# A two-layer vision tower on eight cores: other order of the layer 1 values, of the size sums and of the output projection

## The chip, the cores and the metric

The kernel runs as one program on the 8 cores of one Trainium2 chip. Every core works on 4 of the 32 images and writes its own part of the output; the cores exchange nothing. The metric is the device time of the slowest core in microseconds (us), the median over runs.

## The reference, cut to what matters

```python
h = tok(x)                                   # patches @ W.T + b, class token, positions: (32, 37, 256)
h = layernorm(h + attn0(h))                  # 16 heads of 16
h = layernorm(h + moe(h))                    # 8 experts, top 2, capacity 13 per image and expert, weights We
h = layernorm(h + attn1(h))                  # 16 heads of 64, causal
h = layernorm(h + ffn1(h))                   # ternary weights, int8-like activations

# attn1
q, k, v = (einsum('ntc,hdc->nhtd', h, w) for w in (w_q, w_k, w_v))
a = softmax(mask(q k^T / 8));  y = (a v) as (n, t, 1024);  return y @ w_o

# ffn1: every weight matrix is first made ternary by the mean of its absolute values
weight_quant(w): s = 1 / clip(mean(|w|), 1e-5);  return clip(round(w * s), -1, 1) / s
h = square(relu(act_quant(x) @ wq_gate.T)) * (act_quant(x) @ wq_up.T);  return act_quant(h) @ wq_down.T
```

## The kernel before, in words

The 4 images of a core are 2 pairs (g = 0, 1) of 2 images. A pair lies on 101 partitions (37 tokens, a gap, 37 tokens), 256 features along the free dimension; transposed copies hold features on partitions. Each engine has one hand-written list of calls, and semaphores bind the lists together; nothing is planned at run time.

PSUM's eight banks are handed out by the table `FILLINGS`: each line names a product, its number and its bank or banks, in the order in which TensorE claims them. `claim` makes TensorE wait until the former holder of the bank has been read. So a claim can be a wait for a reader that has nothing to do with the product. One such case: the sum of the router's weights (`wr`, bank 1) is held until VectorE's `centre_wr` has read it, and the next holder of bank 1 is the output projection of layer 0 for the first pair (`y0`, 0), claimed in `residual0(0)`.

All loads are issued by SyncE at the start, in one list, the values' weights of layer 1 (`v1w`) eighth. The layer 1 values (`values1`) are made in three one-pass products: the input and the weights are each split in a rounded high part (`h2t_hi`, `v1w_hi`, type float32r, written by ScalarE) and a low remainder (`h2t_lo`, `v1w_lo`, a subtraction on VectorE), and high by high, high by low and low by high are summed. `values1(g, u)` handles pair g and half u of the 1,024 columns, 6 products of 512 columns. ScalarE's `keep_h2t` copies the transposed second normalisation (`h2_flip`) out of PSUM twice: whole and then rounded.

The mean absolute value of each of the three ternary weights comes from ScalarE (`size_sum`, two halves, each a column of `wabs`), a product with ones on TensorE (`sum_sizes`: `wsum`), and a division and a reciprocal on VectorE (`ternary_mean`, `ternary_inverse`). Then ScalarE scales and rounds the weights (`ternary_round`, two halves) and VectorE clips them (`ternary_keep`).

Layer 1's attention: `project1(f)`, f = 0 to 7, makes queries and keys for 16 heads in 8 pieces, each copied out by ScalarE (`keep_qk1`). Two blocks b of 8 heads follow: `masks(1, b)` and `scores1(b)`, VectorE's `row_max`, ScalarE's exponential, VectorE's `share_rows`, the transposition `p_flip(1, b)`, its copy to SBUF by ScalarE and VectorE (`keep_pt`, half each), `mix1(b)` (probabilities by values), its copy by both (`keep_o1t`), and the output projection `out1(m, start, stop)`, m for the half of the output features, with 8 steps of which 0 to 3 need block 0 and 4 to 7 block 1. `keep_y1t` adds the residual, `y1_flip` turns it back, and the third normalisation and the feed-forward part follow.

`keep_warm(n, bank)` is n products of 512 columns whose result nobody reads.

Of the kernel before, what the change touches and what calls it, by code (L numbers as in the profile page):

```python
# [10 lines left out]
ALU = mybir.AluOpType  # L11
ACT = mybir.ActivationFunctionType
AX = mybir.AxisListType
# [3 lines left out]
CORES, PAIRS = 8, 2  # L17
# [8 lines left out]
D = 256  # L26
# [18 lines left out]
WARM_Q = 4  # L45
WARM_NORM = 6
WARM_YS = 3
WARM_HT = 2
WARM_FFN = 9
WARM_ROUTE = 3  # L50
WARM_FLIP = (0, 2)
# [35 lines left out]
    ("gu", 4, 0), ("gu", 6, 7), ("gu", 5, 1), ("gu", 7, 2), ("hqt", 0, 3), ("hqt", 1, 4), ("down", 0, 1), ("hqt", 2, 5), ("hqt", 3, 0),  # L87
    ("down", 1, 7))
# [4 lines left out]
def vit_tower(nc, consts, xw, qk0w, v0w, o0w, we, qk1w, v1w, o1w, wg, wu, wd, out):  # L93
    ctx = ExitStack()
    with ctx:
        def sb(name, shape, dt=F32):
            return ctx.enter_context(nc.sbuf_tensor(name, shape, dt))
# [4 lines left out]
        def sem(name):  # L102
            return ctx.enter_context(nc.semaphore(name))
# [52 lines left out]
        up_q = wq[:, 1, :].rearrange("p (k n) -> p k n", k=KD)  # L156
        down_q = wq[:, 2, :].rearrange("p (k n) -> p k n", k=KF)
        wabs = sb("wabs", [128, 6])
        wmean = sb("wmean", [128, 3])
        winv = sb("winv", [128, 3])  # L160
        gu_sq = sb("gu_sq", [128, 1])
# [81 lines left out]
        w_in = {k: sem("in_" + k) for k in  # L243
                ["xw0", "xw1", "xw2", "xw3", "const", "q0", "k0", "v0", "o0", "we0", "we1", "we2", "we3", "qk1a", "qk1b", "v1", "o1", "gate", "up", "down"]}
        v1w_hi_ready, v1w_lo_ready = sem("v1w_hi_ready"), sem("v1w_lo_ready")
        whole_h2t, h2t_ready = sem("whole_h2t"), sem("h2t_ready")
        o1t_ready = sem("o1t_ready")
        nmax_ready, p_exp = [sem("nmax0_ready"), sem("nmax1_ready")], [sem("p0_exp"), sem("p1_exp")]
        psums_ready, pshare_ready, p_shared = sem("psums_ready"), sem("pshare_ready"), sem("p_shared")
# [5 lines left out]
        ones_ready, ones_b_ready = sem("ones_ready"), sem("ones_b_ready")  # L255
        tables_ready = sem("tables_ready")
        v0_ones = sem("v0_ones")
        wabs_ready, wmean_ready = sem("wabs_ready"), sem("wmean_ready")
        winv_ready, gu_sq_ready, gu_size_ready = sem("winv_ready"), sem("gu_sq_ready"), sem("gu_size_ready")
        wround, wclip, wq_ready = sem("wround"), sem("wclip"), sem("wq_ready")  # L260
# [24 lines left out]
        def bank_of(kind, n=0):  # L285
            return banks[BANKS_OF[kind, n][0]]
# [117 lines left out]
        def _(pe):  # L404
            def mm(o, l, r, first=True, last=True):
                return nc.tensor.matmul(o, l, r, start=first, stop=last)  # L406

            def mm_parts(o, l_hi, l_lo, r_hi, r_lo, first, last):

                mm(o, l_hi, r_hi, first, False)  # L410
                mm(o, l_hi, r_lo, False, False)
                return mm(o, l_lo, r_hi, False, last)

            def flip(ps, src, blocks, size=128, id_=None, step=GT):
                for i in range(blocks):
# [4 lines left out]
            def keep_warm(n, bank):  # L420

                for _ in range(n):
                    mm(bank[:, :].rearrange("p (r n) -> p r n", r=4), ones_b[:, :], ones_b[:, :].unsqueeze(1).to_broadcast([128, 4, 128]))
# [46 lines left out]
            def masks(layer, b):  # L470

                kind = f"s{layer}"
                claim(pe, kind, b)
                ps = half_banks(kind, b)
                for z in range(2):
                    mm(ps[:, z], ident_b[0:GT, 0:GT], mask_b[:, :].unsqueeze(1).to_broadcast([GT, 4 * PAIRS, S]), True, False)
# [13 lines left out]
            def scores1(b):  # L490

                pe.wait_ge(drained["qk1"], 4 * b + 4)
                for n in range(IMAGES):
                    for i in range(4):
                        for z in range(2):
                            r = slice(64 * z, 64 * z + 64)
                            q, k = q1[r, 4 * b + i, image(0, n)], k1[r, 4 * b + i, image(0, n)]
                            last = mm(tile_of("s1", b, z, i % 2, i // 2 * IMAGES + n, 1), q, k.unsqueeze(1), False, n == IMAGES - 1 and i > 1)
                last.then_inc(full["s1"], 1)
# [137 lines left out]
            def values1(g, u):  # L637
                ps = claim(pe, "v1", 2 * g + u)
                if u == 0:
                    pe.wait_ge(v1w_lo_ready, 2)  # L640
                    pe.wait_ge(h2t_ready, g + 1)
                c = slice(u * 512, (u + 1) * 512)
                for k in range(KD):
                    last = mm_parts(ps[0:GT, :], h2t_hi[g][:, k, :], h2t_lo[g][:, k, :], v1w_hi[:, k, c], v1w_lo[:, k, c],
                                    k == 0, k == KD - 1)
                last.then_inc(full["v1"], 1)

            def project1(f):
                ps = claim(pe, "qk1", f)
                pe.wait_ge(w_in["qk1a" if f < 4 else "qk1b"], 16)  # L650
                if f == 0:
                    pe.wait_ge(whole_h2t, PAIRS)
                for m in range(2):
                    for k in range(KD):
                        c = (2 * f + m) * 128
                        last = mm(ps[:, m * T:(m + 1) * T].rearrange("p (i s) -> p i s", s=S), qk1w_t[:, k, c:c + 128],
                                  packed(h2t[:, k, :]), k == 0, k == KD - 1)
                last.then_inc(full["qk1"], 1)
# [18 lines left out]
            def out1(m, start, stop):  # L677
                if start == 0:
                    claim(pe, "y1t", m)
                    pe.wait_ge(w_in["o1"], 16)  # L680
                pe.wait_ge(o1t_ready, 2 * (start // 4) + 2)
                ps = bank_of("y1t", m)[:, 0:T].rearrange("p (i s) -> p i s", s=S)
                for k in range(start, stop):
                    last = mm(ps, o1w_t[:, k, m * 128:(m + 1) * 128], packed(o1t[:, k, :]), k == 0, k == KO - 1)
                if stop == KO:
                    last.then_inc(full["y1t"], 1)
# [42 lines left out]
            def sum_sizes(i):  # L729

                ps = claim(pe, "wsum", i)
                pe.wait_ge(ones_ready, 1)
                pe.wait_ge(wabs_ready, 2 * i + 2)
                for half in range(2):
                    last = mm(ps[:, 0:1], ones[:, :], wabs[:, 2 * i + half:2 * i + half + 1], half == 0, half == 1)
                last.then_inc(full["wsum"], 1)

            pe.wait_ge(ones_b_ready, 2)
            warm_up()
# [39 lines left out]
            combine(1)  # L779
            h2_flip(0)  # L780
            sum_sizes(0)
            keep_warm(WARM_HT, bank_of("gt", 1))
            values1(0, 0)
            h2_flip(1)
            values1(0, 1)
            for f in range(4):
                project1(f)
            masks(1, 0)
            scores1(0)
            sum_sizes(1)  # L790
            for f in range(4, 8):
                project1(f)
            masks(1, 1)
            scores1(1)
            p_flip(1, 0)
            values1(1, 0)
            values1(1, 1)
            mix1(0)
            p_flip(1, 1)
            sum_sizes(2)  # L800
            out1(0, 0, 4)
            out1(1, 0, 4)
            mix1(1)
            out1(0, 4, KO)
            out1(1, 4, KO)
            y1_flip(0)
# [20 lines left out]
        def _(act):  # L827
            def copy(o, i, scale=1.0):
                return nc.scalar.activation(o, i, ACT.Copy, scale=scale)  # L829
# [50 lines left out]
            def keep_h2t(g):  # L880

                act.wait_ge(full["h2t"], g + 1)
                ps = rows(bank_of("h2t", g), KD)
                copy(h2t[:, :, tokens(g)], ps).then_inc(whole_h2t, 1)
                copy(h2t_hi[g][:, :, :], ps).then_inc(drained["h2t"], 1)

            def keep_qk1(f):
                act.wait_ge(full["qk1"], f + 1)
# [86 lines left out]
            exponentials(0, 1)  # L975
            keep_pt(0, 0)
            keep_pt(0, 1)
            keep_o0t(0)
            keep_o0t(1)
            v1w_high(0)  # L980
            keep_y0(0)
            keep_y0(1)
            keep_y0t(0)
# [34 lines left out]
            keep_pt(1, 0)  # L1018
            exponentials(1, 1)
            keep_v1(1, 0)  # L1020
            keep_v1(1, 1)
            ternary_round(1, 1)
            keep_o1t(0)
            keep_pt(1, 1)
            ternary_round(2, 0)
# [23 lines left out]
        def _(dve):  # L1049
# [162 lines left out]
            def keep_y1t(m):  # L1212

                dve.wait_ge(full["y1t"], m + 1)
                dve.wait_ge(whole_h2t, PAIRS)
                dve.wait_ge(rest_ready, 7)
                nc.vector.tensor_tensor(packed(y1t[:, m, :]), bank_of("y1t", m)[:, 0:T].rearrange("p (i s) -> p i s", s=S),
                                        packed(h2t[:, m, :]), ALU.add).then_inc(drained["y1t"], 1)
# [79 lines left out]
            def ternary_mean(i):  # L1298

                dve.wait_ge(full["wsum"], i + 1)  # L1300
                nc.vector.tensor_scalar(wmean[:, i:i + 1], bank_of("wsum", i)[:, 0:1], 1.0 / (D * FF), EPS, ALU.mult, ALU.max).then_inc(wmean_ready, 1)

            def ternary_inverse(i):
                dve.wait_ge(wmean_ready, i + 1)
# [42 lines left out]
            keep_pt(0, 0)  # L1347
            keep_v0(1)
            keep_pt(0, 1)
            normalise0(0)  # L1350
            normalise0(1)
            centre_wr()
            norm0_front(0)
            norm0_front(1)
            norm0_back(0)
# [22 lines left out]
            ternary_mean(1)  # L1378
            ternary_inverse(1)
            share_rows(0)  # L1380
            row_max(1, 1)
            keep_pt(1, 0)
            share_rows(1)
            gu_sizes()
            keep_o1t(0)
            keep_pt(1, 1)
            ternary_mean(2)
            ternary_inverse(2)
            ternary_keep(1)
            keep_o1t(1)  # L1390
            ternary_keep(2)
# [187 lines left out]
```

## Time and profile before

| what | value |
|---|---|
| median of 3 runs | 91.73 us (91.39 to 94.08) |
| profiled execution, its own time | 91.65 us |
| its span, slowest core (core 6) | 89.5 us (cores 89.0 to 89.5) |
| TensorE products busy | 74.0 us (83%) |
| VectorE busy | 49.8 us (56%) |
| ScalarE busy | 47.6 us (53%) |
| GpSimd busy | 13.9 us (15%) |

The profiled execution is 2.15 us longer than its span; that much lies around the first and last instruction. A timeline row gives start, length, engine, line, operation, operands, count, and in brackets the idle time ahead of it with what ended it. Lengths of products overlap each other: the spacing of their starts is what they cost in a stream. A float32 product stands as two instructions.

### The profile page before, as it was taken

The page shows a single profiled execution, that of the slowest core. Times are in us where ns is not written, and L with a number is a line of the kernel's source. Part 1 is how long each engine was busy: PE and PEld are TensorE (multiplying, and loading weights), DVE is VectorE, ACT ScalarE, POOL GpSimd, SP SyncE. Part 2 cuts the span into 40 slices and gives each one's busy share as a digit, 9 for nine tenths or more (in the row PEclk, how much of TensorE's full clock was granted, in tenths as well). Part 3 has the DMA queues.
Part 4 walks back from the last instruction along what each step waited for, and adds up shares of the span by engine and source line. Part 5 has one row for each costly group of instructions (what it writes and reads, how often), then busy time and mean ns, then how long its engine had stood idle before and what let it go on. Part 6 is the DMA issues. An engine that isn't in the chain of part 4 may idle for free.

```text
span 89.5 us, 2310 instructions; the slowest of 8 cores (89.0 to 89.5 us)
## 1 busy us (share of the span) xinstructions
PE 74.0 (83%) x932; PEld 57.4 (64%) x932; DVE 49.8 (56%) x138; ACT 47.6 (53%) x88; POOL 13.9 (15%) x41
## 2 busy tenths in 40 slices
PE   5968989976896969997999898999977969969500
PEld 5956878965765544564798897869966326447300
DVE  1340255885137678335171573886875874997740
ACT  6000010660376676389768578668930259997810
POOL 7940000000005000022000000000000258200360
PEclk9999999999999999999999999999999999999965
DMA  2889999999999999970000000000000000000003
GB/s 57 258 189 261 321 318 373 282 333 297 357 207 264 337 351 419 405 286 40 4 7 0 0 7 0 0 0 7 0 7 0 0 0 0 0 0 0 0 0 117
DMA packets 3689, 12.32 MB, mean 138 GB/s; under 512 B 352, under 2 KB 1504, under 8 KB 3040
## 3 DMA queue, kind: packets, MB, share of 16 engines
q1 hardware_dynamic: 3680, 12.19, 42.6%
q8 instruction: 7, 0.11, 0.5%
q14 instruction: 2, 0.02, 0.1%
HBM read 11.92 MB, written 0.26 MB: 136 GB/s over the span
## 4 chain that ended last, share of the span: by engine, by line
PE 53%; DVE 18%; DMA 9%; ACT 8%; issue 5%; SPq 3%; DVEq 0%
PE psum L406 46%; DMA cst<-in_consts 9%; PE psum L416 3%; PE psum L511 3%; SPq L381 2%; DVE p L1072 2%; DVE nmax L1070 2%; DVE hmax L1255 1%; DVE stats L1098 1%; SPq L384 1%; ACT v1w_hi L829 1%; DVE k_of L1059 1%; ACT space_xw L829 1%; DVE o L1094 1%; ACT space_qk L939 1%
## 5 line engine op out<-in xcount | busy, mean ns | idle before, releaser
L1430 POOL TENSOR_TENSOR rstd<-var_eps,mhalf 101x1 f32<-101x1 f32 x6 | 3.3, 554 | 64.1 <-DVE var_eps L1108 42.6
L406 PE MATMUL psum<-ones_b 128*128 128x512 bf16 x35 | 9.0, 379 | 0.0
L406 PE MATMUL psum<-h2t,space_qk 128*128 128x148 f32 x64 | 8.5, 288 | 0.0
L406 PEld LDWEIGHTS psum<-h2t,space_qk 128*128 128x128 f32 x64 | 8.2, 188 | 0.1
L925 ACT ACTIVATE ff_raw<-ff_raw,magic_t,winv 128x1024 f32<-128x1024 f32 x6 | 7.3, 1238 | 0.4 <-DVE winv L1305 0.4
L406 PE MATMUL psum<-space_xw 64*37 64x37 f32 (+1 forms) x152 | 5.6, 216 | 1.6 <-DMA space_xw<-in_xw 1.1
L406 PEld LDWEIGHTS psum<-space_xw 64*37 64x37 f32 (+1 forms) x152 | 4.6, 124 | 2.8 <-DMA space_xw<-in_xw 1.6
L919 ACT ACTIVATE wq<-ff_raw 128x1024 bf16<-128x1024 f32 x6 | 6.3, 1053 | 0.0
L1070 DVE TENSOR_REDUCE nmax<-psum 101x16 f32<-101x592 f32 x4 | 3.1, 771 | 5.7 <-PE psum L406 5.7
L829 ACT ACTIVATE q<-psum 128x296 f32<-128x296 f32 x1 | 0.4, 417 | 10.9 <-PE psum L406 10.9
L844 ACT ACTIVATE p<-p 101x592 f32<-101x592 f32 x4 | 2.8, 712 | 4.7 <-DVE p L1072 4.7
L406 PEld LDWEIGHTS psum<-ones_b 128*128 128x128 bf16 x35 | 3.3, 100 | 2.8 <-issue 0.4
L406 PE MATMUL psum<-o1t,space_vo 128*128 128x148 f32 x32 | 4.5, 293 | 0.6 <-DVE o1t L1148 0.6
L406 PE MATMUL psum<-we_raw,xs 128*32 128x256 f32 x64 | 4.1, 383 | 0.8 <-issue 0.8
L406 PEld LDWEIGHTS psum<-o1t,space_vo 128*128 128x128 f32 x32 | 4.1, 188 | 0.7 <-DVE o1t L1148 0.7
L406 PE MATMUL psum<-ones_b,few_ones 128*32 128x64 bf16 x72 | 3.5, 227 | 1.1 <-DVE ones_b L1322 1.1
L406 PE MATMUL psum<-wq,xqt 128*101 128x512 bf16 x16 | 3.8, 380 | 0.5 <-issue 0.5
L511 PE MATMUL psum<-cst,p 101*101 101x101 f32 x32 | 3.8, 261 | 0.5 <-ACT p L844 0.5
L1317 DVE TENSOR_SCALAR wq<-ff_raw 128x2048 bf16<-128x2048 f32 x3 | 3.7, 1217 | 0.8 <-ACT ff_raw L925 0.8
L406 PEld LDWEIGHTS psum<-ones_b,few_ones 128*32 128x32 bf16 x72 | 3.4, 121 | 1.1 <-DVE ones_b L1322 1.1
L829 ACT ACTIVATE space_xw<-psum 128x296 f32<-128x296 f32 x8 | 3.3, 413 | 1.3 <-PE psum L406 1.1
L949 ACT ACTIVATE lack<-psum,mv 101x256 f32<-101x256 f32 x2 | 0.9, 474 | 5.5 <-DVE mv L1227 5.5
(187 smaller groups left out, 166.0 us busy)
## 6 DMA issues: line engine op xcount, KB each, us to landing
we_raw<-in_we SPq DMA_DIRECT2D x4, 512.0 KB, 12.9
space_qk<-in_qk1w SPq DMA_DIRECT2D x2, 1024.0 KB, 23.0
space_vo<-in_v1w SPq DMA_DIRECT2D x1, 1024.0 KB, 10.3
ff_raw<-in_wg SPq DMA_DIRECT2D x1, 1024.0 KB, 17.4
ff_raw<-in_wu SPq DMA_DIRECT2D x1, 1024.0 KB, 23.3
ff_raw<-in_wd SPq DMA_DIRECT2D x1, 1024.0 KB, 25.1
space_vo<-in_o1w SPq DMA_DIRECT2D x1, 1024.0 KB, 25.8
space_w<-in_qk0w SPq DMA_DIRECT2D x2, 256.0 KB, 7.9
```

What stands on the lines that cost most here:

```text
L381: sp.dma_start(space_xw[:, c], blocks(xw, 128 * c.start, c.stop - c.start)).then_inc(w_in[f"xw{i}"], 16)
L406: return nc.tensor.matmul(o, l, r, start=first, stop=last)
L416: last = nc.tensor.transpose(ps[0:size, i * step:i * step + GT], src[:, i * size:(i + 1) * size], (ident if id_ is None else id_)[0:GT, 0:GT])
L511: last = nc.tensor.transpose(banks[BANKS_OF[kind, b][m // 4]][0:GT, m % 4 * GT:(m % 4 + 1) * GT], pairs_of[:, m, 0:GT], ident[0:GT, 0:GT])
L829: return nc.scalar.activation(o, i, ACT.Copy, scale=scale)
L844: nc.scalar.activation(p[b][:, :, 0:S], p[b][:, :, 0:S], ACT.Exp).then_inc(p_exp[layer], 1)
L919: nc.scalar.activation(wq[:, i, c], ff_raw[i][:, c], ACT.Abs, accum_out=wabs[:, 2 * i + half:2 * i + half + 1]).then_inc(wabs_ready, 1)
L925: nc.scalar.activation(x, x, ACT.Identity, scale=winv[:, i:i + 1], bias=magic_t[:, :]).then_inc(wround, 1)
L1070: nc.vector.tensor_reduce(nmax[b][:, :, :], half_banks(f"s{layer}", b), AX.X, ALU.max, negate=True).then_inc(nmax_ready[layer], 1)
L1072: nc.vector.tensor_tensor(score_rows(b), half_banks(f"s{layer}", b), nmax[b][:, :, :].unsqueeze(3).to_broadcast([GT, 2, 8, S]), ALU.add).t ...
L1317: nc.vector.tensor_scalar(wq[:, i, :], ff_raw[i][:, :], ROUND, 1.0, ALU.subtract, ALU.min).then_inc(wclip, 1)
L1430: nc.gpsimd.tensor_tensor(rstd[g][:, i:i + 1], var_eps[g][:, i:i + 1], mhalf[0:GT, :], ALU.pow).then_inc(ln_rstd, 1)
```

## The change

Seven edits, all in the order of work or in how a small result is made:

1. `keep_h2t` writes the high part first and the whole second. `values1(g, 0)` waits for the high part, runs its four products with it, waits for the low part and runs the other two. The two idle products (`WARM_HT`) ahead of it are gone.
2. `sum_sizes` is one product with two columns instead of two products with one; VectorE adds the two columns (`tensor_reduce` into `wsize`) ahead of the division.
3. `sum_sizes(1)` stands ahead of `scores1(0)` instead of behind it, and `sum_sizes(2)` ahead of `scores1(1)` instead of behind `p_flip(1, 1)`; its bank is 5 instead of 4. VectorE's `ternary_mean(2)` and `ternary_inverse(2)` move from behind `keep_pt(1, 1)` to behind `share_rows(0)`.
4. The output projection's first halves stand around the second mix: `out1(0, 0, 4)`, `mix1(1)`, `out1(1, 0, 4)`.
5. ScalarE: the first half of `v1w_high` stands ahead of both `keep_o0t` instead of behind them.
6. ScalarE: `ternary_round(1, 1)` stands ahead of `keep_v1(1, 1)`.
7. VectorE: `centre_wr` stands ahead of both `normalise0` instead of behind them.

```diff
-    ("pt1", 1, 2, 3), ("wsum", 2, 4), ("y1t", 0, 6), ("y1t", 1, 7), ("ot1", 1, 4, 5), ...
+    ... ("s1", 1, 2, 3), ("wsum", 2, 5), ("pt1", 0, 6, 7), ("v1", 2, 4), ("v1", 3, 5), ("ot1", 0, 0, 1),
+    ("pt1", 1, 2, 3), ("y1t", 0, 6), ("ot1", 1, 4, 5), ("y1t", 1, 7), ...
...
             def values1(g, u):
                 if u == 0:
                     pe.wait_ge(v1w_lo_ready, 2)
-                    pe.wait_ge(h2t_ready, g + 1)
+                    pe.wait_ge(h2t_hi_ready, g + 1)
                 for k in range(KD):
-                    last = mm_parts(ps[0:GT, :], h2t_hi[g][:, k, :], h2t_lo[g][:, k, :], v1w_hi[:, k, c], v1w_lo[:, k, c],
-                                    k == 0, k == KD - 1)
+                    mm(ps[0:GT, :], h2t_hi[g][:, k, :], v1w_hi[:, k, c], k == 0, False)
+                    mm(ps[0:GT, :], h2t_hi[g][:, k, :], v1w_lo[:, k, c], False, False)
+                if u == 0:
+                    pe.wait_ge(h2t_ready, g + 1)
+                for k in range(KD):
+                    last = mm(ps[0:GT, :], h2t_lo[g][:, k, :], v1w_hi[:, k, c], False, k == KD - 1)
...
             def sum_sizes(i):
-                for half in range(2):
-                    last = mm(ps[:, 0:1], ones[:, :], wabs[:, 2 * i + half:2 * i + half + 1], half == 0, half == 1)
-                last.then_inc(full["wsum"], 1)
+                mm(ps[:, 0:2], ones[:, :], wabs[:, 2 * i:2 * i + 2]).then_inc(full["wsum"], 1)
...  TensorE's list
             sum_sizes(0)
-            keep_warm(WARM_HT, bank_of("gt", 1))
             values1(0, 0)
...
             masks(1, 0)
+            sum_sizes(1)
             scores1(0)
-            sum_sizes(1)
             for f in range(4, 8):
                 project1(f)
             masks(1, 1)
+            sum_sizes(2)
             scores1(1)
             p_flip(1, 0)
             values1(1, 0)
             values1(1, 1)
             mix1(0)
             p_flip(1, 1)
-            sum_sizes(2)
             out1(0, 0, 4)
+            mix1(1)
             out1(1, 0, 4)
-            mix1(1)
             out1(0, 4, KO)
             out1(1, 4, KO)
...  ScalarE
-                copy(h2t[:, :, tokens(g)], ps).then_inc(whole_h2t, 1)
-                copy(h2t_hi[g][:, :, :], ps).then_inc(drained["h2t"], 1)
+                copy(h2t_hi[g][:, :, :], ps).then_inc(h2t_hi_ready, 1)
+                copy(h2t[:, :, tokens(g)], ps).then_inc(drained["h2t"], 1)
...
             keep_pt(0, 1)
+            v1w_high(0)
             keep_o0t(0)
             keep_o0t(1)
-            v1w_high(0)
...
             keep_v1(1, 0)
+            ternary_round(1, 1)
             keep_v1(1, 1)
-            ternary_round(1, 1)
...  VectorE
             def ternary_mean(i):
-                nc.vector.tensor_scalar(wmean[:, i:i + 1], bank_of("wsum", i)[:, 0:1], 1.0 / (D * FF), EPS, ALU.mult, ALU.max).then_inc(wmean_ready, 1)
+                nc.vector.tensor_reduce(wsize[:, i:i + 1], bank_of("wsum", i)[:, 0:2], AX.X, ALU.add).then_inc(wsize_ready, 1)
+                dve.wait_ge(wsize_ready, i + 1)
+                nc.vector.tensor_scalar(wmean[:, i:i + 1], wsize[:, i:i + 1], 1.0 / (D * FF), EPS, ALU.mult, ALU.max).then_inc(wmean_ready, 1)
...
             keep_pt(0, 1)
+            centre_wr()
             normalise0(0)
             normalise0(1)
-            centre_wr()
...
             share_rows(0)
+            ternary_mean(2)
+            ternary_inverse(2)
             row_max(1, 1)
...
             keep_pt(1, 1)
-            ternary_mean(2)
-            ternary_inverse(2)
             ternary_keep(1)
```

## Rows read from the trace of the kernel before

**Rows 1.** Page, 40 slices: TensorE's granted clock in tenths of full speed.
```profile
PEclk9999999999999999999999999999999999999965
```
**Rows 2.** Timeline, TensorE: start, us, engine, line, operation, count, [idle ahead <- releaser].
```profile
22.68 0.68 PE L406 MATMUL psum<-cst,h0t 128*101 128x128 f32 x4 [1.11 <-DVE wr_even L1127]
...
24.06 1.94 PE L406 MATMUL psum<-space_w,o0t 128*101 128x256 f32 x8
```
**Rows 3.** Timeline, VectorE, around the first normalisation.
```profile
21.14 0.26 DVE L1092 RECIPROCAL rsum<-psum 101x16 f32<-101x16 f32 x1 [1.05 <-PE psum L406]
...
22.40 0.23 DVE L1127 SCALAR_TENSOR_TENSOR wr_even<-psum,cst 128x8 f32<-128x8 f32 x2
25.78 0.43 DVE L1098 BATCH_NORM_STATS2 stats<-y 101x6 f32<-101x256 f32 x1 [3.15 <-ACT y L829]
```
**Rows 4.** Timeline, ScalarE, the same stretch.
```profile
23.57 0.34 ACT L829 ACTIVATE o0t<-psum 128x202 f32<-128x202 f32 x1 [3.55 <-PE psum L416]
...
24.42 1.05 ACT L829 ACTIVATE v1w_hi<-space_vo 128x1024 fp32r<-128x1024 f32 x1
25.37 0.38 ACT L829 ACTIVATE y<-psum 101x256 f32<-101x256 f32 x1
```
**Rows 5.** SyncE's issue of the values' weights, and DMA issues: us to landing.
```profile
5.84 0.72 SPq L388 DMA_DIRECT2D space_vo<-in_v1w  x1
...
space_vo<-in_v1w SPq DMA_DIRECT2D x1, 1024.0 KB, 10.3
```
**Rows 6.** Timeline, TensorE, ahead of the layer 1 values.
```profile
40.07 0.53 PE L406 MATMUL psum<-wabs,ones 128*128 128x1 f32 x4
...
41.52 0.45 PE L406 MATMUL psum<-v1w_hi,h2t_hi 128*101 128x512 f32 x1 [0.47 <-DVE h2t_lo L1137]
```
**Rows 7.** Timeline, ScalarE, the same stretch.
```profile
40.27 0.34 ACT L829 ACTIVATE h2t<-psum 128x202 f32<-128x202 f32 x1 [0.28 <-PE psum L406]
40.51 0.33 ACT L829 ACTIVATE h2t_hi<-psum 128x202 fp32r<-128x202 f32 x1
```
**Rows 8.** Timeline, VectorE: the low part of the input.
```profile
41.01 0.37 DVE L1137 TENSOR_TENSOR h2t_lo<-h2t,h2t_hi 128x202 fp32r<-128x202 f32 x1
```
**Rows 9.** Timeline, GpSimd, the same stretch.
```profile
40.97 0.55 POOL L1430 TENSOR_TENSOR rstd<-var_eps,mhalf 101x1 f32<-101x1 f32 x1 [2.34 <-DVE var_eps L1108]
```
**Rows 10.** Timeline, TensorE, scores of both blocks and the second projections.
```profile
49.46 0.80 PE L406 MATMUL psum<-space_xw 64*37 64x37 f32 x64 [0.25 <-ACT space_xw L829]
50.19 0.61 PE L406 MATMUL psum<-wabs,ones 128*128 128x1 f32 x4
50.66 4.27 PE L406 MATMUL psum<-h2t,space_qk 128*128 128x148 f32 x32
...
55.44 0.80 PE L406 MATMUL psum<-space_xw 64*37 64x37 f32 x64 [0.24 <-ACT space_xw L829]
```
**Rows 11.** Timeline, VectorE: the second mean. ScalarE: the seventh projection's copy.
```profile
51.81 0.15 DVE L1301 TENSOR_SCALAR wmean<-psum 128x1 f32<-128x1 f32 x1
...
54.31 0.41 ACT L829 ACTIVATE space_xw<-psum 128x296 f32<-128x296 f32 x1
```
**Rows 12.** Timeline, TensorE, from the third sum to the output projection's end.
```profile
61.72 0.53 PE L406 MATMUL psum<-wabs,ones 128*128 128x1 f32 x4
62.13 2.25 PE L406 MATMUL psum<-o1t,space_vo 128*128 128x148 f32 x16
64.31 1.16 PE L406 MATMUL psum<-pt,space_w 37*64 37x37 f32 x64
66.08 2.28 PE L406 MATMUL psum<-o1t,space_vo 128*128 128x148 f32 x16 [0.60 <-DVE o1t L1148]
```
**Rows 13.** Timeline, ScalarE: the third weight's rounding.
```profile
62.80 2.38 ACT L925 ACTIVATE ff_raw<-ff_raw,magic_t,winv 128x1024 f32<-128x1024 f32 x2 [0.37 <-DVE winv L1305]
```
**Rows 14.** Timeline, VectorE: the second weight's clipping.
```profile
62.68 1.21 DVE L1317 TENSOR_SCALAR wq<-ff_raw 128x2048 bf16<-128x2048 f32 x1
63.92 0.69 DVE L1319 TENSOR_SCALAR wq<-wq 128x2048 bf16<-128x2048 bf16 x1
```

More of the change, by code:

```diff
@@ L47 @@
 WARM_YS = 3
-WARM_HT = 2
 WARM_FFN = 9
@@ L158, in vit_tower @@
         wabs = sb("wabs", [128, 6])
+        wsize = sb("wsize", [128, 3])
         wmean = sb("wmean", [128, 3])
@@ L245, in vit_tower @@
         v1w_hi_ready, v1w_lo_ready = sem("v1w_hi_ready"), sem("v1w_lo_ready")
-        whole_h2t, h2t_ready = sem("whole_h2t"), sem("h2t_ready")
+        h2t_hi_ready, h2t_ready = sem("h2t_hi_ready"), sem("h2t_ready")
         o1t_ready = sem("o1t_ready")
@@ L257, in vit_tower @@
         v0_ones = sem("v0_ones")
+        wsize_ready = sem("wsize_ready")
         wabs_ready, wmean_ready = sem("wabs_ready"), sem("wmean_ready")
@@ L406, in mm @@
                 return nc.tensor.matmul(o, l, r, start=first, stop=last)
[L408 to L412, printed above, removed]
             def flip(ps, src, blocks, size=128, id_=None, step=GT):
@@ L651, in project1 @@
                 if f == 0:
-                    pe.wait_ge(whole_h2t, PAIRS)
+                    pe.wait_ge(drained["h2t"], PAIRS)
                 for m in range(2):
@@ L1214, in keep_y1t @@
                 dve.wait_ge(full["y1t"], m + 1)
-                dve.wait_ge(whole_h2t, PAIRS)
+                dve.wait_ge(drained["h2t"], PAIRS)
                 dve.wait_ge(rest_ready, 7)
```

4 rows, old and new, of the table FILLINGS are left out of this document.

## The prediction

> **What bounds the kernel now.** I read the page first, then the chain of waits, then the timelines of TensorE, ScalarE and VectorE from 19 us to 69 us, and last the DMA issues. TensorE is busy 83% of the span and its granted clock stays in the full level until the last two slices [rows 1]: what is saved is idle time and products of TensorE, or another engine's work that it waits for. Four stalls lie in the stretch that the change touches. TensorE waits 1.11 us for `wr_even` [rows 2]; 0.47 us for the low part of the input [rows 6]; some tenths for the last projection's copy ahead of each `scores1` [rows 10]; and 0.60 us for the copy of the second mix [rows 12]. Off TensorE, ScalarE does `v1w_high` just ahead of the copy of `y0` for which VectorE waits [rows 3, 4].
>
> **Edit 7, `centre_wr`.** Bank 1 passes from `wr` to `y0`, so the residual product waits for two tiny VectorE instructions that stand last, at 22.40. VectorE had been idle 1.05 us ahead of its first reciprocal at 21.14, so from about 20.1; there the two (0.23 us) fit and delay nothing [rows 3]. TensorE then begins the residual at 22.68 - 1.11 = 21.57, and the output projection of layer 0 at 24.06 - 1.11 = 22.95 [rows 2]. The next possible waits: VectorE's second normalisation ended where `wr_even` began, 22.4 to 22.5, and the flip that needs it would start some 0.25 us before 22.95. It just holds. Gain 1.11 us, at worst 1.0.
>
> **Edit 5, `v1w_high`.** The projection's 8 instructions take 1.94 us [rows 2], so the first pair's `y0` is full about 1.1 us after their start, now 25.15; ScalarE reads it at 25.37, because `v1w_high` runs 24.42 to 25.47 [rows 4]. About 0.2 us are lost there. Moved, it runs in ScalarE's idle 3.55 us ahead of 23.57 [rows 4], if its weights are in: issued at 5.84, landed 10.3 us later, 16.1 [rows 5]. It ends near 21.1, before the first `o0t` copy is due at 23.57 - 1.11 = 22.46. Gain 0.2 us (0.1 to 0.3). VectorE's statistics, which waited 3.15 us for `y` [rows 3], start 1.3 us earlier, and GpSimd and the router follow. The expert stage keeps its length; its weights land far ahead. **First term 1.3 us.**
>
> **Edit 1, values from the high part.** ScalarE's first copy runs at 40.27 for 0.34 us, the second from 40.51 to 40.84 [rows 7]. With the high part first, the values can start about 0.14 us after 40.6 (the distance from 41.38, the end of `h2t_lo`, to 41.52 now): 40.74, if TensorE is free. `sum_sizes(0)` begins at 40.07 and the idle products that followed it are gone [rows 6]. Gain 41.52 - 40.74 = 0.78 us. Next late is the low part. VectorE's chain ahead of it gets the added reduce. No row has one of two columns; below, the 0.15 us of the mean's own read of PSUM [rows 11] is the nearest, above, 0.26 us for 16 columns [rows 3]. I take 0.15 plus 0.03 for the hand-over: `h2t_lo` runs 41.19 to 41.56 instead of 41.01 to 41.38 [rows 8] and its products may start at 41.70. The four high products, 0.23 us apart, occupy TensorE until 41.7. The two meet; at the upper price 0.1 us is lost. Here a rule can be weighed. `h2t_lo` reads two inputs in SBUF and ran its 0.37 us inside GpSimd's `rstd`, 40.97 to 41.52 [rows 8, 9]. The Trainium skill ("SBUF — State Buffer", "Who interferes with whom") says that a VectorE instruction with two SBUF inputs contends with a GpSimd one that reads SBUF, and that the later one waits for all of the earlier; by that the term would be some 0.45 us. The overlap in the rows shows no such block, so I keep 41.56; the other case is rival D. The removed idle products cost nothing: TensorE's gap stays about 0.4 us, as now, at full clock. ScalarE's `keep_h2t(1)` ends by about 43.5, before the projections are due at 44.0. **Second term 0.78 us.**
>
> **Edits 2 and 3, sums ahead of scores.** The second sum stands between `scores1(0)` and the projections and costs 50.66 - 50.19 = 0.47 us [rows 10]. One product costs half, 0.23 us (0.2 to 0.47), and stands where TensorE waits for ScalarE's last copy; its size sums were done by then. So TensorE gets the 0.47 us. `project1(6)` needs bank 0, which this sum holds until `ternary_mean(1)`: ready now at 51.81 + 0.15 - 49.46 = 2.50 us after `scores1(0)` starts [rows 10, 11], then 2.68; TensorE arrives 0.73 + 2.06 = 2.79 after it (the scores' 50.19 - 49.46, and two of four projections, half of 4.27 less its tail). A stall of at most 0.15 us. What is late next is ScalarE: its copies of the seventh and eighth projections follow `size_sum(2, 1)`. The seventh started at 54.31 [rows 11], 4.85 after `scores1(0)`; the eighth can follow 0.37 later and takes 0.42, so `scores1(1)` starts at about 5.68 instead of 5.98 (55.44 - 49.46) [rows 10]. ScalarE takes back 0.17 of the 0.47, and covers the possible stall. The third sum fits in the same wait. **Third term 0.3 us** (0.1 to 0.47).
>
> **Edits 3, 4 and 6, around the second mix.** Count from `scores1(1)`. Now the third sum starts at 6.28, costs 62.13 - 61.72 = 0.41, the 16 first-half products 2.18, the mix starts at 8.87 and the second half at 10.64, after a stall [rows 12]. Then: `out1(0, 0, 4)` from 6.28 to 7.37; mix to 8.46; `out1(1, 0, 4)` to 9.55. The mix's results are full near 8.6 (its row's 1.16 us and the hand-over after 7.37). ScalarE: without the wait of 0.37 for `winv` the third weight's two roundings start at 62.43, 6.97 after, and take 2.38 [rows 13]: to 9.3; the copy of the mix (0.41, as [rows 11]) to 9.65. Roundings do not yield, so the new stall is 9.65 + 0.05 against 9.55, some 0.13 us. VectorE: clipping takes 1.2 + 0.7 us [rows 14] from 7.0 and its copy ends at 9.4, sooner. Second half at 9.68. **Fourth term 10.64 - 9.68 = 0.96 us** (0.7 to 1.1). Edit 6 puts a 1.2 us rounding ahead of `keep_v1(1, 1)`, which only `mix1(1)` waits for, two microseconds later: nothing, and it frees ScalarE for the first mix's copy. Behind the output projection VectorE has the third weight's clipping, 1.9 us from 9.4 to 11.3; the last projection result comes at 12.0. Covered; if it were late by its whole slack of 0.7 us, nothing would show.
>
> **Sum.** 1.3 + 0.78 + 0.3 + 0.96 = 3.34 us. The stages behind 68 us keep their lengths. The profiled execution's 91.65 us becomes 88.3; against the median 91.73 it is 88.4. I say **88.3**.
>
> **Rivals.**
> - *A. One term is given back.* Each edit moves work to a spot where the next wait lies 0.0 to 0.2 us behind; a sum at its upper price (0.24 us, three times partly exposed), the flip's input late, or a different meeting of ScalarE's long roundings (1.2 us each) with the copy of the mix. Costs 0.6 to 1.5 us: 88.9 to 89.8. For it: the slack is thin at four places. Against it: each is bounded by a row.
> - *B. Two terms are lost.* The stall ahead of the second half is as long as now because a rounding starts just before the mix is full (one rounding is 1.2 us), and the first term is cut to the 0.2 us by another holder of a bank. Gain 1.3 to 1.7 us: 90.0 to 90.5. Against: the claims read one by one show no other holder.
> - *C. Slower.* ScalarE works in order; `v1w_high(0)` now stands ahead of `keep_o0t`, so a late landing of the values' weights holds the output projection of layer 0. It decides from a landing of 22.46 - 1.05 = 21.4 us; the whole gain is gone at 24.7, and the time is 93.6 at 26.5. The weights landed at 16.1 in this trace [rows 5], five microseconds of slack. Loads issued later in the same list land later than that, so a disturbed order could do it; I see no sign.
> - *D. The low part waits for GpSimd.* `rstd` keeps its place until 41.52, `h2t_lo` runs after it, to 41.89, and the low products start at 42.03 instead of 41.70: 0.33 us lost, 88.7 us. For it only the rule named above; against it the overlap [rows 8, 9].
> - *E. The first wait isn't for `wr_even`*: then 1.1 us are missing, 89.4.
>
> **How the numbers follow.** Chances: forecast 88.3 with its own bounds (87.9 to 88.8) 0.61; D 0.03; A 0.20; E 0.02; B 0.08; C 0.04; some faster outcome below 87.9 (ScalarE or VectorE overlapping better than I allow) 0.02. The range 87.8 to 89.5 holds the forecast and most of A. This kernel's measurement tells about 2% from no change, here 1.83 us: faster by over 2% means below 89.9. That takes in the forecast, A, D, E and the first tail: 0.88; within 2%: 0.09; slower: 0.03.
>
> **What would show it.** Right: no idle of TensorE behind `wr_even`, the residual 1.1 us earlier; `v1w_high` near 20 us; the values starting 0.14 us after the high part's copy with no gap between their fourth and fifth product; both sums inside the waits ahead of the scores; 0.1 to 0.2 us of idle ahead of the second half of the output projection. Wrong: a gap inside the values, TensorE waiting for `wmean` ahead of the seventh projection, or ScalarE's roundings still running at the end of the mix by more than 0.5 us.

## The result, and the profile after

The changed kernel takes 87.96 us (median of 6 runs, 87.82 to 88.23), the kernel before 91.67 us beside it. The ratio is 0.9609, 95% interval 0.9581 to 0.9636, so 3.6 us or 3.9% faster. Forecast were 88.3 us and a range of 87.8 to 89.5. Some runs fall into a slower state with a lower clock; ratios here and below use the other runs alone.

The page after, its busy times and clock; the span is 85.9 us, 3.6 less:

```profile
span 85.9 us, 2297 instructions; the slowest of 8 cores (85.2 to 85.9 us)
PE 72.6 (85%) x924; PEld 57.2 (67%) x924; DVE 49.5 (58%) x141; ACT 47.4 (55%) x88; POOL 13.9 (16%) x41
PEclk9999999999999999999999999999999999999985
```

TensorE's busy time fell by 1.4 us only; the rest of the gain was idle. Spans also hold the landing of the first loads and of the output, which differ from run to run: the first mix starts at 19.48 in the trace before and at 19.84 after, and the end behind the last VectorE row is 0.38 us shorter after. The two cancel here by chance. So I compare distances between starts on TensorE's timeline, the median over the eight cores. They repeat to 0.05 us from core to core, while whole times of one kernel spread by a per cent. The first column alone is wider: a core sits near one of two values 0.08 us apart (3.38 and 3.46 in the changed kernel), so that its median moves between 3.38 and 3.46 from trace to trace of kernels that are alike there; like compared with like, its gain is 1.17:

| kernel | mix to projection of layer 0 | to first flip of `h2` | to values | to projections | to `scores1(0)` | to 5th projection | to `scores1(1)` | to `mix1(0)` | to `y1_flip` | sum |
|---|---|---|---|---|---|---|---|---|---|---|
| before | 4.59 | 15.60 | 1.88 | 3.25 | 4.69 | 1.20 | 4.78 | 4.40 | 9.01 | 49.39 |
| changed | 3.43 | 15.40 | 1.11 | 3.24 | 4.70 | 0.73 | 4.80 | 4.41 | 7.99 | 45.80 |

(The sum is of unrounded medians.) Term by term: 1.16 for `centre_wr`, 0.20 for `v1w_high`, 0.77 for the values, 0.45 for the sums ahead of the scores (0.47 and 0.02 given back), 1.02 around the second mix; 3.59 us in all, against 3.34 forecast.

TensorE's timeline after, layer 0; [rows 2] had the first of these at 22.68 with 1.11 us of idle:

```profile
19.84 2.08 PE L407 MATMUL psum<-v,pt 101*64 101x34 f32 x64
21.86 0.68 PE L407 MATMUL psum<-cst,h0t 128*101 128x128 f32 x4
...
23.25 1.94 PE L407 MATMUL psum<-space_w,o0t 128*101 128x256 f32 x8
```

The residual product follows the mix with no bracket: nothing is waited for. On VectorE and ScalarE the two moved pieces lie in what was idle time [rows 3, 4]:

```profile
20.37 0.23 DVE L1123 SCALAR_TENSOR_TENSOR wr_even<-psum,cst 128x8 f32<-128x8 f32 x2
21.50 0.26 DVE L1088 RECIPROCAL rsum<-psum 101x16 f32<-101x16 f32 x1 [0.90 <-PE psum L407]
```
```profile
20.28 1.05 ACT L825 ACTIVATE v1w_hi<-space_vo 128x1024 fp32r<-128x1024 f32 x1
22.76 0.34 ACT L825 ACTIVATE o0t<-psum 128x202 f32<-128x202 f32 x1 [1.44 <-PE psum L411]
```

The values after, TensorE, then ScalarE, VectorE and GpSimd; they answer to [rows 6, 7, 8, 9]:

```profile
39.07 0.30 PE L407 MATMUL psum<-wabs,ones 128*128 128x2 f32 x2
39.75 0.44 PE L407 MATMUL psum<-v1w_hi,h2t_hi 128*101 128x512 f32 x1 [0.38 <-ACT h2t_hi L825]
...
40.49 0.40 PE L407 MATMUL psum<-v1w_lo,h2t_hi 128*101 128x512 f32 x1
40.73 0.63 PE L407 MATMUL psum<-v1w_hi,h2t_lo 128*101 128x512 f32 x2
```
```profile
39.27 0.34 ACT L825 ACTIVATE h2t_hi<-psum 128x202 fp32r<-128x202 f32 x1 [0.28 <-PE psum L407]
```
```profile
39.74 0.15 DVE L1297 TENSOR_REDUCE wsize<-psum 128x1 f32<-128x2 f32 x1
...
40.20 0.35 DVE L1133 TENSOR_TENSOR h2t_lo<-h2t,h2t_hi 128x202 fp32r<-128x202 f32 x1
...
42.53 0.37 DVE L1133 TENSOR_TENSOR h2t_lo<-h2t,h2t_hi 128x202 fp32r<-128x202 f32 x1 [1.71 <-ACT h2t L825]
```
```profile
39.97 0.55 POOL L1428 TENSOR_TENSOR rstd<-var_eps,mhalf 101x1 f32<-101x1 f32 x1 [2.34 <-DVE var_eps L1104]
```

The first product starts 0.14 us after the end of the high part's copy (39.61), and the fifth 0.24 us after the fourth, as in a stream: the low part came in time. The reduce costs 0.15 us and shifts what follows by 0.19. `h2t_lo` started 0.23 us after GpSimd's `rstd` (39.97 to 40.52, though GpSimd's spans are rough) and ran beside it for 0.35 us; the second pair's, with GpSimd idle, took 0.37. So rival D, the block that the Trainium skill ("SBUF — State Buffer", "Who interferes with whom") would give, isn't seen: by that rule the low products would have started near 41.0, and they started at 40.73.

Around the second mix, TensorE and ScalarE after; they answer to [rows 12, 13]:

```profile
53.23 0.80 PE L407 MATMUL psum<-space_xw 64*37 64x37 f32 x64
...
59.52 1.22 PE L407 MATMUL psum<-o1t,space_vo 128*128 128x148 f32 x8
60.67 1.16 PE L407 MATMUL psum<-pt,space_w 37*64 37x37 f32 x64
61.76 3.37 PE L407 MATMUL psum<-o1t,space_vo 128*128 128x148 f32 x24
```
```profile
60.13 2.36 ACT L921 ACTIVATE ff_raw<-ff_raw,magic_t,winv 128x1024 f32<-128x1024 f32 x2
62.39 0.41 ACT L825 ACTIVATE o1t<-psum 128x296 f32<-128x296 f32 x1
```

The last 24 instructions, of which 8 belong to the first half, show no bracket. The second half is due about 62.87, and ScalarE's copy ends at 62.80. Read start by start, its first two instructions lie 0.21 us apart where the others lie 0.13 apart, on every core and in the repeat too: a stall of 0.08 us, which the merged row hides. It is absent in the run with `ternary_round(1, 1)` moved back, where this copy ends 0.5 us ahead of its use.

### The profile page after: what moved, and what is told of

Read it like the earlier page. It is cut to its first block, busy times and chain, and to the rows that moved or that the text cites. A ratio compares the mean times of both kernels' runs of the same rounds, so it can differ in the third digit from the quotient of the medians.

```text
span 85.9 us, 2297 instructions; the slowest of 8 cores (85.2 to 85.9 us)
## 1 busy us (share of the span) xinstructions
PE 72.6 (85%) x924; PEld 57.2 (67%) x924; DVE 49.5 (58%) x141; ACT 47.4 (55%) x88; POOL 13.9 (16%) x41
## 4 chain that ended last, share of the span: by engine, by line
PE 56%; DVE 15%; ACT 10%; DMA 9%; issue 5%; SPq 1%; DVEq 0%; ACTq 0%
PE psum L407 49%; DMA space_xw<-in_xw 9%; PE psum L411 3%; PE psum L506 3%; DVE p L1068 3%; DVE nmax L1066 3%; ACT space_xw L825 2%; ACT p L840 2%; DVE hmax L1251 1%; ACT wq L915 1%; ACT space_qk L935 1%; SPq L382 1%; DVE stats L1094 1%; DVE stats L1218 1%; DVE space_qk L1247 1%
## 5 line engine op out<-in xcount | busy, mean ns | idle before, releaser
L407 PE MATMUL psum<-ones_b 128*128 128x512 bf16 x33 | 8.4, 379 | 0.0
L506 PEld LDWEIGHTS psum<-cst,p 101*101 101x101 f32 x32 | 3.2, 168 | 0.7 <-issue 0.6
## 6 DMA issues: line engine op xcount, KB each, us to landing
ff_raw<-in_wg SPq DMA_DIRECT2D x1, 1024.0 KB, 16.5
```

The lines of the kernel that those rows point to most:

```text
L506: last = nc.tensor.transpose(banks[BANKS_OF[kind, b][m // 4]][0:GT, m % 4 * GT:(m % 4 + 1) * GT], pairs_of[:, m, 0:GT], ident[0:GT, 0:GT])
```

## The experiments

Theory: five waits of TensorE, each gone or shortened by its own edit, add up, and none hangs on the others except ScalarE's order around the mixes. Rivals: the moved work matters by its own length only; the idle products were what cost; ScalarE's order sets the end whatever TensorE does. Eight kernels each undo one edit, one does one edit alone, one repeats the changed kernel, two delay a load. The chips of these runs took 92.75, 92.09 and 92.22 us for the kernel before, so medians are to be read against these; ratios are to the kernel before on the same chip. Their intervals reach 0.002 to 0.008 to either side, 0.2 to 0.7 us, so the terms are read in the distances of the table's kind. Where a product changes its place, its line in `FILLINGS` goes with it; the cut diffs leave that out.

**`centre_wr` back** (undoes edit 7).

```diff
             keep_pt(0, 1)
-            centre_wr()
             normalise0(0)
             normalise0(1)
+            centre_wr()
```

> The changed kernel with centre_wr back behind both normalise0. My theory: the residual product of layer 0 waits for bank 1 again, as it did before; between the start of the first mix and of layer 0's output projection lie 4.58 us instead of 3.41, and the whole is 1.1 to 1.2 us slower than the changed kernel, about 89.1 us. Rival: the wait was put down to the wrong engine and the second normalisation would have held TensorE anyway; then at most 0.3 us slower, 88.2 us.

90.04 us, ratio 0.9744 (0.9666 to 0.9822). The first distance is 4.55 instead of 3.43 (1.12 us; 1.17 value by value), all others as in the changed kernel. TensorE:

```profile
23.25 0.68 PE L407 MATMUL psum<-cst,h0t 128*101 128x128 f32 x4 [1.11 <-DVE wr_even L1123]
```

The wait is back to the hundredth. The second normalisation did not hold TensorE anyway.

**`centre_wr` alone**, on the kernel before (the diff above, reversed).

> The kernel before with only centre_wr moved ahead of normalise0. Theory: 1.1 us faster than before, 90.6 us, ratio 0.988. Rival: without the other edits the gain is lost to v1w_high, which then stands on the chain with all of its 1 us: 91.4 us.

91.08 us beside 92.22, ratio 0.9874 (0.9817 to 0.9932), 1.1 us. The first distance is 3.42 instead of 4.59, all others are those of the kernel before. So two VectorE instructions of 0.23 us together, moved by two lines, are a third of the whole gain, and need none of the rest.

**`v1w_high(0)` back** (undoes edit 5).

```diff
-            v1w_high(0)
             keep_o0t(0)
             keep_o0t(1)
+            v1w_high(0)
```

> The changed kernel with v1w_high(0) back behind both keep_o0t. Theory: ScalarE's 1.05 us conversion then ends 0.2 us after y0 of the first pair is full, so 0.2 us slower, 88.2 us. Rival: all of its 0.94 us stood on the chain of waits before and comes back, 88.9 us.

88.92 us, ratio 0.9628 (0.9568 to 0.9687), which alone says nothing. The second distance is 15.60, as before the change, against 15.40: 0.20 us. Though the chain of waits gave that conversion 0.94 us, only its last 0.2 us held anybody, since `y0` was not full earlier. ScalarE:

```profile
23.48 1.05 ACT L825 ACTIVATE v1w_hi<-space_vo 128x1024 fp32r<-128x1024 f32 x1
24.43 0.38 ACT L825 ACTIVATE y<-psum 101x256 f32<-101x256 f32 x1
```

**Both parts awaited first** (undoes the order of edit 1, not the idle products).

```diff
                 if u == 0:
                     pe.wait_ge(v1w_lo_ready, 2)
                     pe.wait_ge(h2t_hi_ready, g + 1)
+                    pe.wait_ge(h2t_ready, g + 1)
...
-                if u == 0:
-                    pe.wait_ge(h2t_ready, g + 1)
-                for k in range(KD):
...  keep_h2t
-                copy(h2t_hi[g][:, :, :], ps).then_inc(h2t_hi_ready, 1)
-                copy(h2t[:, :, tokens(g)], ps).then_inc(drained["h2t"], 1)
+                copy(h2t[:, :, tokens(g)], ps).then_inc(h2t_hi_ready, 1)
+                copy(h2t_hi[g][:, :, :], ps).then_inc(drained["h2t"], 1)
```

> The changed kernel with the values waiting for both parts before their first product and the whole copied out before the high part; the idle products stay out. Theory: the start of the values goes back behind h2t_lo, which now also has the added reduce ahead of it: 0.9 us slower, 88.9 us. Rival: what paid was the removal of the two idle products; then within 0.1 us of the changed kernel, 88.0 us.

89.55 us, ratio 0.9667 (0.9599 to 0.9736). The distance from the flip to the values is 2.05 against 1.11: 0.94 us, more than the edit's 0.77, by the reduce that now stands ahead of `h2t_lo`. TensorE:

```profile
39.42 0.30 PE L407 MATMUL psum<-wabs,ones 128*128 128x2 f32 x2
41.05 0.45 PE L407 MATMUL psum<-v1w_hi,h2t_hi 128*101 128x512 f32 x1 [1.32 <-DVE h2t_lo L1131]
```

**The idle products back** (undoes only their removal).

```diff
             sum_sizes(0)
+            keep_warm(2, bank_of("gt", 1))
             values1(0, 0)
```

> The changed kernel with the two idle products back between the first size sum and the values. Theory: TensorE has 0.45 us free there, the two take 0.43 us, so 0.0 to 0.1 us slower, 88.0 us, and the granted clock is the same with and without. Rival: they stood on the path, 0.4 us slower, 88.4 us; second rival: without them the clock suffers, and this kernel is faster than the changed one.

89.00 us, ratio 0.9603 (0.9543 to 0.9663). The distance to the values is 1.11, the same to the hundredth. They fit in the gap; their removal bought nothing and cost nothing in clock, which is 1.00 on every core from 20 to 80 us with and without them:

```profile
40.47 0.30 PE L407 MATMUL psum<-wabs,ones 128*128 128x2 f32 x2
40.63 0.59 PE L407 MATMUL psum<-ones_b 128*128 128x512 bf16 x2
41.15 0.45 PE L407 MATMUL psum<-v1w_hi,h2t_hi 128*101 128x512 f32 x1
```

**Sums back** (undoes edit 3).

```diff
             masks(1, 0)
-            sum_sizes(1)
             scores1(0)
+            sum_sizes(1)
...
             masks(1, 1)
-            sum_sizes(2)
             scores1(1)
...
             p_flip(1, 1)
+            sum_sizes(2)
             out1(0, 0, 4)
...  VectorE
             share_rows(0)
-            ternary_mean(2)
-            ternary_inverse(2)
...
             keep_pt(1, 1)
+            ternary_mean(2)
+            ternary_inverse(2)
             ternary_keep(1)
```

> The changed kernel with the second size sum back behind scores1(0), the third back behind p_flip(1, 1), and the third mean and reciprocal back on VectorE behind keep_pt(1, 1); each sum stays one product. Theory: 0.23 us for each sum on TensorE, and ScalarE's two long roundings start 0.4 us later and hold the copy of the second mix, so that TensorE waits 0.2 to 0.3 us ahead of the second half of the output projection: 0.6 to 0.75 us slower, 88.6 to 88.7 us. Rival: the sums' place does not matter beyond their own length, 0.45 us slower, 88.4 us.

89.31 us, ratio 0.9693 (0.9660 to 0.9726). Distances: 0.97 against 0.73 for the second sum; 8.66 against 7.99 from the mix to the flip, of which 0.2 is the sum itself. The rest, some 0.45 us from start to start, is the new wait (its bracket below shows 0.29, as it counts only from the modelled end of the last product): 0.9 us in all, somewhat more than I expected. ScalarE's roundings wait for `winv`, the copy of the mix comes after them, and TensorE waits for that copy:

```profile
61.92 2.38 ACT L921 ACTIVATE ff_raw<-ff_raw,magic_t,winv 128x1024 f32<-128x1024 f32 x2 [0.55 <-DVE winv L1303]
64.20 0.40 ACT L825 ACTIVATE o1t<-psum 128x296 f32<-128x296 f32 x1
```
```profile
64.66 2.28 PE L407 MATMUL psum<-o1t,space_vo 128*128 128x148 f32 x16 [0.29 <-ACT o1t L825]
```

So the two sums' own time on TensorE is about half of the edit's worth, and the time at which `winv` exists is the other half. This split is read from the rows; no run moves one without the other.

**Mix behind both first halves** (undoes edit 4).

```diff
             out1(0, 0, 4)
-            mix1(1)
             out1(1, 0, 4)
+            mix1(1)
```

> The changed kernel with the second mix back behind both first halves of the output projection. Theory: the mix starts 1.1 us later, its results are copied while TensorE has nothing to do, and a stall of 0.6 us returns: 88.6 us, with 10.25 us from scores1(1) to the second half instead of 9.62. Rival: ScalarE's roundings set the second half's start in either order; then no slower, 88.0 us.

89.24 us, ratio 0.9716 (0.9657 to 0.9775). The last distance is 8.58 against 7.99, 0.59 us, and the old stall stands again, for the copies of the mix and not for ScalarE's roundings:

```profile
61.81 1.16 PE L407 MATMUL psum<-pt,space_w 37*64 37x37 f32 x64
63.57 2.28 PE L407 MATMUL psum<-o1t,space_vo 128*128 128x148 f32 x16 [0.60 <-DVE o1t L1144]
```
```profile
63.05 0.42 ACT L825 ACTIVATE o1t<-psum 128x296 f32<-128x296 f32 x1 [0.43 <-PE psum L407]
```

ScalarE had finished its roundings and waited 0.43 us for the mix itself, so they do not set this stall.

**Rounding behind `keep_v1(1, 1)`** (undoes edit 6).

```diff
             keep_v1(1, 0)
-            ternary_round(1, 1)
             keep_v1(1, 1)
+            ternary_round(1, 1)
```

> The changed kernel with ternary_round(1, 1) back behind keep_v1(1, 1). I costed this edit at nothing. Working from the new trace: the rounding would then run until 59.45 and the copy of the first mix until 59.8, while the output projection is due at 59.52, so 0.3 us slower, 88.25 us. Rival, as I predicted: nothing, 88.0 us.

88.80 us, ratio 0.9648 (0.9624 to 0.9672). The last distance is 8.34 against 7.99: 0.35 us. With the third sum gone from this spot, the output projection is due at once, and the first mix's copy is late by ScalarE's rounding:

```profile
60.35 1.24 PE L407 MATMUL psum<-o1t,space_vo 128*128 128x148 f32 x8 [0.25 <-ACT o1t L825]
```
```profile
58.66 1.23 ACT L921 ACTIVATE ff_raw<-ff_raw,magic_t,winv 128x1024 f32<-128x1024 f32 x1
59.79 0.41 ACT L825 ACTIVATE o1t<-psum 128x296 f32<-128x296 f32 x1
```

**Two products for each sum** (undoes edit 2).

```diff
-                mm(ps[:, 0:2], ones[:, :], wabs[:, 2 * i:2 * i + 2]).then_inc(full["wsum"], 1)
+                for half in range(2):
+                    last = mm(ps[:, 0:1], ones[:, :], wabs[:, 2 * i + half:2 * i + half + 1], half == 0, half == 1)
+                last.then_inc(full["wsum"], 1)
```
(and `ternary_mean` reads the one column without the reduce).

> The changed kernel with each size sum as two products of one column and no reduce. Theory: the sums stand in waits that nearly hold two products; scores1(0) and scores1(1) start 0.05 to 0.1 us later each, 0.1 us slower in all, 88.1 us. Rival: 0.23 us for each of three, 88.65 us.

88.72 us, ratio 0.9624 (0.9599 to 0.9649). Distances 4.72 against 4.70 and 4.83 against 4.80: 0.05 us in all. Where the sums now stand, their length hardly matters.

**The changed kernel again.**

> The changed kernel again, on the chip of the next three: 0.96 of the kernel before, 88.0 us. If other runs on this chip stand apart, this one tells how the chip does.

88.75 us, ratio 0.9647 (0.9598 to 0.9697); the distances are those of the first trace within 0.02, their sum 45.79. The ratio lies 0.0038 above the first one, 0.35 us, and outside that one's interval (0.9581 to 0.9636), though the two intervals overlap. So one kernel's ratio moves from one set of runs to the next by as much as edit 5 or edit 6 is worth, and the small terms rest on the distances alone.

**The values' weights loaded late**, with the conversion in its new and in its old place.

```diff
             sp.dma_start(o0w_t, o0w).then_inc(w_in["o0"], 16)
-            sp.dma_start(v1w_raw, v1w).then_inc(w_in["v1"], 16)
             for j in range(4):
                 ...
                 sp.dma_start(we_raw[:, c], we[:, c]).then_inc(w_in[f"we{j}"], 16)
+            sp.dma_start(v1w_raw, v1w).then_inc(w_in["v1"], 16)
```

> The changed kernel with the load of the values' weights issued behind the four loads of the experts' weights. They should land near 23.7 us instead of 15 to 16. Theory (rival C of the prediction): ScalarE works in order, v1w_high(0) holds keep_o0t until 24.75, two microseconds too long: 90.0 us, and the values are far from needing the weights. Rival: the landing moves less, under 21.4 us, and nothing shows, 88.0 us.

> The same late load, but v1w_high(0) behind both keep_o0t as in the kernel before. Theory: ScalarE's wait then holds only keep_y0, from 24.05 to about 24.75, so 0.5 to 0.7 us slower than the changed kernel, 88.6 us, and faster than the kernel with the conversion in front. Rival: a late landing costs the same in either place.

The first took 94.28 us in the median, with runs from 92.14 to 98.34 and no ratio. The second took 93.26 us, ratio 1.0164 (1.0093 to 1.0235). Both are slower than expected, 90.0 and 88.6 us. With the conversion in front (core 5), the weights land near 24 us and hold the `o0t` copies, and through them TensorE for 2.57 us; the median first distance is 5.87 instead of 3.43, 2.4 us more where 2 were expected. ScalarE, then TensorE:

```profile
24.03 1.06 ACT L825 ACTIVATE v1w_hi<-space_vo 128x1024 fp32r<-128x1024 f32 x1 [4.08 <-DMA space_vo<-in_v1w]
```
```profile
25.46 1.94 PE L407 MATMUL psum<-space_w,o0t 128*101 128x256 f32 x8 [2.57 <-ACT o0t L825]
```

In its old place the first distance is 3.46, undisturbed, and the second grows: by 0.3 to 1.4 us on the six cores that kept their clock, 1.1 on three of them, where 0.5 to 0.7 were expected. `y` waits for the conversion that waits for the load (core 4):

```profile
24.49 1.06 ACT L825 ACTIVATE v1w_hi<-space_vo 128x1024 fp32r<-128x1024 f32 x1 [0.76 <-DMA space_vo<-in_v1w]
```

What I had not allowed for is the clock. In the second kernel core 5 is at 90.6 us, 2.8 us behind the next slowest. Its windows (columns: stretch, its length, busy time and count of TensorE products, weight loads, VectorE, ScalarE, GpSimd, granted clock, DMA share, GB/s):

```profile
26.00:28.00 2.00, 1.26 (x12) 1.00 (x9) 1.47 (x11) 1.12 (x3) 1.13 (x2) 1.00 0.98 276
28.00:30.00 2.00, 1.92 (x5) 0.86 (x6) 0.88 (x7) 1.84 (x4) 0.00 (x0) 0.59 1.01 229
...
36.00:38.00 2.00, 2.00 (x19) 0.89 (x12) 0.99 (x1) 0.30 (x1) 0.00 (x0) 0.50 1.04 391
```

From about 28.4 to 38 us TensorE was granted half of its clock, the 1.2 GHz level, and the experts' 32 instructions took 3.64 us there, against 1.93 on core 4 of the same run with nearly the same stalls and the full clock. On core 6 of the first kernel TensorE was idle for 3.07 us, and the clock was at 0.50 from 26 to 30 us and below 1.00 from 24 to 32. So the late load shows the mechanism of rival C, but the whole times of the two kernels do not measure it; they hold this second effect too. That the old place is less exposed is shown by the distances only: on the cores that kept their clock the late load costs 1.8 to 2.7 us with the conversion in front, and 0.3 to 1.4 us with it behind. What the two whole times would be at one and the same clock, these runs leave open.

So none of the three rivals holds as a whole: edit 5 moved 1.05 us of work and gained 0.20, the idle products were worth nothing, and at the second mix TensorE's order alone is worth 0.59 us.

## Why the prediction was right, point by point

- **`centre_wr`, 1.11 us: measured 1.16** (1.12 and 1.17 by the two experiments). The bank's table named the wait, and the row its size.
- **`v1w_high`, 0.2 us: measured 0.20**, from both sides. Rival C's place and threshold exist, but the weights landed between 16.0 and 16.5 us on every core of the trace after, so they had five microseconds to spare.
- **Values, 0.78 us: measured 0.77.** The step that mattered was the low part just meeting the fourth product; the reduce was costed at 0.18 us and shifted the chain by 0.19. Costing the idle products at nothing was right, also in the other direction.
- **Sums ahead of scores, 0.3 us: measured 0.45. This term was mis-sized.** I let ScalarE take back 0.17 us, from the old row of the seventh copy at 4.85 us after `scores1(0)`. In the old trace the sixth projection came late by the sum ahead of it, and its copy with it. With the sum gone the fifth and sixth copies held ScalarE 0.59 us, not 0.73 (ScalarE, before, then after):

```profile
52.54 0.83 ACT L829 ACTIVATE space_xw<-psum 128x296 f32<-128x296 f32 x2
53.27 1.05 ACT L919 ACTIVATE wq<-ff_raw 128x1024 bf16<-128x1024 f32 x1
```
```profile
50.78 0.70 ACT L825 ACTIVATE space_xw<-psum 128x296 f32<-128x296 f32 x2
51.37 1.05 ACT L915 ACTIVATE wq<-ff_raw 128x1024 bf16<-128x1024 f32 x1
```

  The seventh started 4.71 us after `scores1(0)`, and only 0.02 us were given back. The feared wait for `wmean` did not occur.
- **Around the second mix, 0.96 us: measured 1.02.** The stall that I put ahead of the second half at 0.13 us is 0.08: ScalarE's roundings started 0.07 us sooner, and the copy behind them just meets TensorE. Counted from start to start, the old stall was worth 0.67 us (1.98 us between the last product ahead of the mix and the first behind it, 1.31 now). With the third sum's 0.41 us, less the 0.08, that makes 1.00; 0.03 us more lie at the projection's first products. Experiment "mix behind both" gave 0.59 us, as worked out.
- **Edit 6, costed at nothing: wrong taken by itself.** The prediction said that it frees ScalarE for the first mix's copy, but gave that no price. It is worth 0.35 us once the third sum has left its place. Since the sum of the term already assumed the copy to be in time, the total did not suffer. That was partly luck, since no price was worked out: without edit 6, 0.35 of the third sum's 0.41 us would have been lost again. In the kernel before, the sum covered that wait: the copy ended at 61.98, just ahead of the projection at 62.13 [rows 12] (ScalarE, before):

```profile
61.57 0.41 ACT L829 ACTIVATE o1t<-psum 128x296 f32<-128x296 f32 x1
```

- **Sum:** 3.34 forecast, 3.59 measured in distances; the profiled executions' spans differ by 3.6 us. Three of the rivals' times are added up wrong by 0.1 to 0.2 us: D comes to 88.6, the upper end of B to 90.4, and C's landing at 26.5 to 93.4 or 93.5. The forecast uses none of them.

The parts overlap in two spots. Undone one at a time they cost 1.12, 0.20, 0.94, 0.89, 0.59, 0.35 and 0.05 us, 4.1 in all and more than 3.59. Some 0.36 us of the excess lie around the second mix: the second half of the output projection waits for the latest of several things, and each edit alone can restore one of them. Another 0.17 us are the reduce, which delays the values only if they wait for the low part.

## What to carry to other kernels

Where a result is handed on by reusing its bank, ask who reads the old content last in its engine's order: a 0.2 us read at the end of a list cost 1.1 us on another engine. Move small obligations into idle time ahead of the critical chain, and price a removed piece of work by the lateness that it causes, not by its length on the chain (0.94 us on the chain, 0.20 us won). When several edits converge on one wait, go through the engines' orders with new times for all of them, not with the old rows.

## What was unexpected in the hardware

In the two kernels with a late load, stalls of 0.7 to 3 us between 22 and 28 us were followed by TensorE's granted clock falling to 0.50, the 1.2 GHz level, on four of eight cores in the one (24 to 32 us at the longest) and on two of eight in the other (core 5: 28.4 to 38 us). These cores ended last in their runs: at 89.0 to 91.1 us against 88.0 to 88.8, and at 87.8 and 90.6 against 85.9 to 87.0. The other cores had the same instructions and nearly the same stalls, and the longer stall did not pick them out: in the first kernel core 4 fell after 1.97 us without work, while cores 3 and 5 kept the full clock after 2.51 and 2.57 us. So on core 5 of the second kernel a wait of about one microsecond was followed by some four more at the low clock (a second distance of 20.50 us, against 16.47 on core 4), and the slowest core is what counts. Why one core falls and another does not, and whether the stalls or something else of the late load set it off, no run here shows. In all twelve other traces every core keeps 1.00 from 20 to 80 us.
